# Routing of the second expert layer moved into the small attention, batch by batch

### What does this kernel compute?

```python
# _L1_ffn_ref, x is xn of the second layer
x = x + _layernorm(_attention(x, Wq, bq, Wk, bk, Wv, bv, Wo, bo), ln1_g, ln1_b)
probs = softmax(x @ gate_w + gate_b)             # 8 experts
top_v, top_i = top_k(probs, 2)
moe = sum_e combine[:, e] * (gelu(x @ W1[e] + b1[e]) @ W2[e] + b2[e])
x = x + _layernorm(moe, ln2_g, ln2_b)
# the second layer
s = _L1_attn_ref(xn, ...)                        # causal attention with a ghost term
x = x + s * silu(_L1_ffn_ref(xn, ...))
```

### Which lines change?

`layer1_route` is gone. Its work stands in the small attention: the output is normalised, joined and gated batch by batch, two to three steps behind the heads; the choice of experts, the places and the scatter run once per four batches (9 parts; the first has three batches, the last one). The rows in SBUF keep the joined values for the last join, which no longer loads them. The causal weights are now loaded and split at the start of the causal attention. The loops of VectorE, ScalarE and GpSimd in the small attention are written out instead of looped; TensorE's loop stays. The short operations of the choice (`pick_first`, `pick_second`, `locate`) are spread over the slots of the steps with j = 2, 3 and 0; the excerpt shows their slots, not all operations.

```diff
             @block.gpsimd                                  # small_attention
...
+                def power(b):
+                    pool.wait_ge(stats_ready, b + 1)
+                    nc.gpsimd.tensor_tensor(z_std[:], z_stats[b % 2][:, :, 1], t["eps"][:].to_broadcast([P, 2]), ALU.add)\
+                        .then_inc(shifted_var, 1)
+                    pool.wait_ge(shifted_var, b + 1)
+                    wait(pool, normed, b - 1)
+                    nc.gpsimd.tensor_tensor(z_rstd[b % 2][:], z_std[:], exponent[:], ALU.pow).then_inc(rstd_ready, 1)
+
+                def join(b):
+                    tiles = row[:, 2 * b:2 * b + 2, 0:D]
+                    nc.gpsimd.tensor_tensor(tiles, tiles, over(b1[:], 2, 1), ALU.add).then_inc(x_shifted, 1)
+                    pool.wait_ge(normed, b + 1)
+                    nc.gpsimd.tensor_tensor(zn[b % 2][:], zn[b % 2][:], over(g1[:], 2, 1), ALU.mult).then_inc(scaled, 1)
...
+                    nc.gpsimd.tensor_tensor(zn[b % 2][:], tiles, zn[b % 2][:], ALU.add).then_inc(x1_ready, 1)
+                    pool.wait_ge(x1_ready, b + 1)
+                    nc.gpsimd.tensor_copy(tiles, zn[b % 2][:]).then_inc(x1_kept, 1)
...
+                def scatter(c, a, quarter):
+                    lo, hi = part_tiles(c)
+                    for u in range(max(lo, 4 * quarter), min(hi, 4 * quarter + 4)):
+                        pool.indirect_dma_start(d["rows1"], bass.IndirectOffsetOnAxis(slot[:, c, a, u:u + 1], 0),
+                                                row[:, part_base(c) + u, :], None).then_inc(scattered, 16)
+                        sent[0] += 1
...
-                by_fours(pool, N, step)
+                for m in range(N + 12):
+                    j = m % 4
                     if exists(m + 1):
                         split_max(m + 1, (j + 1) % 4)
                     if exists(m + 4):
                         split(m + 4, j)
+                    c = m // 4 - 2
+                    if 0 <= c < PARTS:
+                        if j == 0:
+                            label(c, 0)
+                            pool.wait_ge(routed, c + 1)
+                        if j == 2:
+                            label(c, 1)
+                        scatter(c, j // 2, j % 2)
+                    if exists(m - 2):
+                        power(m - 2)
+                        join(m - 2)
+                pool.wait_ge(scattered, 16 * sent[0])
...
             @block.vector                                  # small_attention
...
+                def statistics(b):
+                    dve.wait_ge(z_ready, b + 1)
+                    for i in range(2):
+                        last = nc.vector.bn_stats(z_parts[b % 2][:, i, :], zn[b % 2][:, i, :])
+                    last.then_inc(z_parted, 1)
+                    dve.wait_ge(z_parted, b + 1)
+                    for i in range(2):
+                        last = nc.vector.bn_aggr(z_stats[b % 2][:, i, :], z_parts[b % 2][:, i, :])
+                    last.then_inc(stats_ready, 1)
+
+                def normalise(b):
+                    dve.wait_ge(rstd_ready, b + 1)
+                    for i in range(2):
+                        last = nc.vector.tensor_scalar(zn[b % 2][:, i, :], zn[b % 2][:, i, :], z_stats[b % 2][:, i, 0:1],
+                                                       z_rstd[b % 2][:, i:i + 1], ALU.subtract, ALU.mult)
+                    last.then_inc(normed, 1)
...
                             if (g, k) == (1, 3) and exists(m - 2):
                                 output(m - 2)
                             if g in (2, 3) and k == 1 and exists(m - 1):
                                 divide(m - 1, g - 2)
+                            if (g, k) == (2, 0) and exists(m - 2):
+                                statistics(m - 2)
+                            if (g, k) == (2, 3) and exists(m - 2):
+                                normalise(m - 2)
+                            if (g, k) == (3, 2) and exists(m - 3):
+                                logits(m - 3)
+                            if j == 2 and 0 <= m // 4 - 1 < PARTS:
+                                pick_first(m // 4 - 1, 4 * g + k)
+                            if j == 3 and 0 <= m // 4 - 1 < PARTS:
+                                pick_second(m // 4 - 1, 4 * g + k)
+                            if j == 0 and 0 <= m // 4 - 2 < PARTS:
+                                locate(m // 4 - 2, 4 * g + k)
...
-                rounds(dve, step)
+                for m in range(N + 9):
+                    step(m, m % 4)
+                tile_table(nc, link, t, r, n_tiles, listed)
...
             @block.tensor                                  # small_attention
...
+                def turn_x(m, j):
+                    pe.wait_ge(x1_ready, m - 2)
...
+                    for r_ in range(2):
+                        last = nc.tensor.transpose(ps_m[:, r_ * P:(r_ + 1) * P], zn[(j + 1) % 2][:, r_, :], t["ident"][:])
+                    last.then_inc(xT_done, 1)
+
+                def gate(m, j):
+                    pe.wait_ge(xT_ready, m - 2)
+                    for r_ in range(2):
+                        last = nc.tensor.matmul(ps_m[:, r_ * EXPERTS:(r_ + 1) * EXPERTS],
+                                                xT[(j + 1) % 2][:, r_ * P:(r_ + 1) * P], gw[:], start=True, stop=True)
+                    last.then_inc(g_done, 1)
+
+                def counts(c):
+                    pe.wait_ge(chosen_ready, c)
+                    flat = chosen[:].rearrange("p t e -> p (t e)")
+                    nc.tensor.matmul(ps_m[:, T:T + 2 * PT * EXPERTS], t["before"][:], flat, start=True, stop=True)
+                    nc.tensor.matmul(ps_m[:, T + P:T + P + 2 * PT * EXPERTS], t["ones"][:], flat, start=True, stop=True)\
+                      .then_inc(counted, 1)
...
+                    if (g, k) == (2, 2) and exists(m - 3):
+                        turn_x(m, j)
+                    if (g, k) == (3, 1) and exists(m - 3):
+                        gate(m, j)
+                    if (g, k) == (3, 1) and j == 3 and not (isinstance(c, int) and c == 0):
+                        counts(c)
...
-def layer1_route(nc, t, d, a):
...
             @block.sync                                    # causal_attention
...
+                sp.dma_start(w[:], d["a_w"]).then_inc(w_in, 16)
                 load(0, 0)
                 load(1, 1)
-                close_regions(sp, d["rows1"], d["pads1"], t["ends1"], closed)
...
             @block.gpsimd                                  # causal_attention
...
-                for m in range(SCATTER_BATCHES):
-                    for p in range(HP):
-                        scatter(HP * m + p)
-                        normalise(m, p)
-                for m in range(SCATTER_BATCHES, N):
+                pool.wait_ge(w_hi_ready, 1)
+                nc.gpsimd.tensor_tensor(w_lo[:], w[:], w_hi[:], ALU.subtract).then_inc(w_lo_ready, 1)
+                for m in range(N):
                     for p in range(HP):
                         normalise(m, p)
-                pool.wait_ge(scattered, 32 * TILES)
...
             @block.scalar                                  # causal_attention
...
+                act.wait_ge(w_in, 16)
+                nc.scalar.activation(w_hi[:], w[:], ACT.Copy).then_inc(w_hi_ready, 1)
                 high_part(0, 0)
...
             @block.sync                                    # layer1_join
...
-                    if c < 2:
-                        sp.dma_start(x1[:, c % 2, :, :], rows("x1_rows", c)).then_inc(x1_in[c % 2], 16)
```

More of the change, by code:

```diff
@@ L31 @@
 CT = TILES // CHUNKS
+FOUR = 4
+PARTS = BATCH // FOUR + 1
+PT = 2 * FOUR
 N_STATE = 32
@@ L945, in by_fours, with in_fours, part_of, part_tiles @@
         step(m, m % 4)
+def in_fours(eng, count, more, step):
+    for m in range(4):
+        step(m, m, 0)
+    with eng.Fori(1, count // 4 - 1) as i:
+        for j in range(4):
+            step(4 * i + j, j, i)
+    for m in range(count - 4, count + more):
+        step(m, m % 4, m // 4)
+def part_of(b):
+    c = (b + 1) // FOUR
+    return c, 2 * (b - FOUR * c + 1)
+def part_tiles(c):
+    return 2 if c == 0 else 0, 2 if c == PARTS - 1 else PT
+def part_base(c):
+    return 2 * FOUR * c - 2
 PAIR_OF_ONES = 1.0 + 0x3F80 / 2 ** 23
@@ L998, in small_attention @@
         ps_q, ps_m = pb("ps_q", [P, 512], F32), pb("ps_m", [P, 512], F32)
+        row, slot, weight = t["row"], t["slot1"], t["weight1"]
+        g1, b1 = sb("ln1_g", [P, D], F32), sb("ln1_b", [P, D], F32)
+        gw, gb = sb("gw1", [P, EXPERTS], F32), sb("gb1", [P, EXPERTS], F32)
+        zn = many(2, sb, "zn", [P, 2, D], F32)
+        z_parts, z_stats = many(2, sb, "z_parts", [P, 2, 6], F32), many(2, sb, "z_stats", [P, 2, 2], F32)
+        z_std, z_rstd, exponent = sb("z_std", [P, 2], F32), many(2, sb, "z_rstd", [P, 2], F32), sb("exponent", [P, 2], F32)
@@ new lines, in small_attention @@
+        xT = many(2, sb, "x1T", [P, T], F32)
+        soft = many(2, sb, "soft", [P, PT, EXPERTS], F32)
```

(187 more changed lines are left out.)

219 lines of the change are left out of this document (34 added, 185 removed).

### Where does the old version spend its time?

How to read it: one execution, slowest core, us unless ns; L and a number is a source line. 1 busy time by engine, 2 the same in 40 slices (tenths; PEclk the granted TensorE clock), 3 DMA queues, 4 the chain that set the end, 5 groups by cost and what they waited for, 6 DMA issues and landing times. The chain is left out here.

```text
span 2647.9 us, 57230 instructions
## 1 busy us (share of the span) xinstructions
PE 2150.9 (81%) x17532; PEld 1599.8 (60%) x17532; DVE 1785.6 (67%) x5920; ACT 1331.2 (50%) x3879; POOL 1094.7 (41%) x1300
## 2 busy tenths in 40 slices
PE   3879522999999996459999999999999997999800
PEld 3479511455555553447777777777777776888800
DVE  6557473667776674667777777777777774555536
ACT  1123320466666665526666666666666664555422
POOL 1746532122222212136666666434334333555525
PEclk9989755699999998679999999999999998999955
DMA  6258644345554541210000000000000003777683
GB/s 135 69 167 238 185 141 38 37 55 56 54 57 53 56 47 45 64 32 23 21 22 21 21 21 22 11 4 5 5 4 4 4 2 118 209 209 202 190 235 89
DMA packets 176188, 196.45 MB, mean 74 GB/s; under 512 B 18096, under 2 KB 140080, under 8 KB 175664
## 3 DMA queue, kind: packets, MB, share of 16 engines
q1 hardware_dynamic: 162736, 167.48, 29.3%
q0 software_dynamic: 13312, 27.49, 2.9%
HBM read 120.46 MB, written 50.63 MB: 65 GB/s over the span
## 5 line engine op out<-in xcount | busy, mean ns | idle before, releaser
L1700 POOL TENSOR_TENSOR a_prob<-a_prob,a_rec 128x256 f32<-128x256 f32 (+1 forms) x512 | 411.8, 823 | 482.9 <-DVE a_rec L1815 482.9
L1737 ACT ACTIVATE a_prob<-a_prob,a_nmax 128x128 f32<-128x128 f32 (+1 forms) x1024 | 452.6, 444 | 279.3 <-DVE a_nmax L1802 279.3
L1207 DVE TENSOR_REDUCE f_nmax<-f_ps_s 128x2 f32<-128x512 f32 x512 | 338.7, 688 | 142.6 <-PE f_ps_s L1281 138.2
L1133 ACT ACTIVATE f_prob<-f_ps_t 128x512 f32<-128x512 f32 x512 | 299.8, 602 | 215.7 <-PE f_ps_t L1290 210.2
L1802 DVE CUSTOM_DVE_ANT_0 a_prob<-a_ps_s,a_future 128x128 f32<-128x128 f32 (+1 forms) x1024 | 304.1, 353 | 14.0 <-PE a_ps_s L1882 2.1
L673 POOL DMA_INDIRECT scratch_outs<-y,places x224 | 224.8, 1003 | 85.2 <-issue 81.9
L1894 PE MATMUL a_ps_t<-ident,a_prob 128*128 128x128 f32 x1536 | 233.8, 283 | 6.7 <-ACT a_probT L1746 4.0
L1882 PE MATMUL a_ps_s<-a_kT,a_qT 64*128 64x128 f32 (+1 forms) x2048 | 238.5, 351 | 0.0
L1281 PE MATMUL f_ps_s<-f_ks,f_qs 65*128 65x256 bf16 x1024 | 210.0, 289 | 29.9 <-DVE f_nmax L1207 18.3
L1290 PE MATMUL f_ps_t<-f_qs,f_ks 68*128 68x256 bf16 x1024 | 204.8, 283 | 24.8 <-DMA f_qs<-f_mT 19.8
L702 ACT ACTIVATE w_hi<-w 128x512 fp32r<-128x512 f32 x112 | 70.6, 631 | 299.7 <-DMA w<-in_w 299.1
(11 more groups left out here) (238 smaller groups left out, 4701.8 us busy)
## 6 DMA issues: line engine op xcount, KB each, us to landing
w<-in_w SPq DMA_DIRECT2D x112, 578.0 KB, 4.0
xr<-scratch_rows SPq DMA_DIRECT2D x112, 130.0 KB, 2.2
f_qs<-f_parts SPq DMA_DIRECT2D x192, 64.0 KB
f_ks<-f_parts SPq DMA_DIRECT2D x192, 64.0 KB
scratch_xnT<-xnT_b SPq DMA_DIRECT2D x16, 256.0 KB, 2.1
scratch_x_rows<-x SPq DMA_DIRECT2D x4, 1024.0 KB, 5.5
f_slab<-scratch_xnT SPq DMA_DIRECT2D x32, 128.0 KB, 2.1
scratch_x_rows<-row SPq DMA_DIRECT2D x4, 1024.0 KB, 5.0
```

What stands on the lines that cost most here:

```text
L1133: nc.scalar.activation(prob[g % 2][:, k, :], ps_t[h % 2][:], ACT.Exp).then_inc(exp_done, 1)
L1207: nc.vector.tensor_reduce(nmax[j % 2][:, :, h], ps_s[h % 2][:].rearrange("p (r k) -> p r k", r=2), AX_X, ALU.max, negate=True).then_inc(ma ...
L1700: last = nc.gpsimd.tensor_tensor(cols, cols, over(rec[p % 2][:, q, :], (q + 1) * P, 2), ALU.mult)
L1737: last = nc.scalar.activation(prob[p % 4][:, h, cols], prob[p % 4][:, h, cols], ACT.Exp, bias=nmax[p % 2][:, q, h:h + 1], scale=-1.0, accu ...
```

### How long did it take before?

| what | value |
|---|---|
| median of 3 runs | 2640.61 us (2624.31 to 2663.56) |
| profiled execution, its own time | 2649.83 us |
| span of the profile | 2647.9 us |
| TensorE (PE) busy over the span | 2150.9 us, 81% |
| VectorE (DVE) busy over the span | 1785.6 us, 67% |
| ScalarE (ACT) busy over the span | 1331.2 us, 50% |
| GpSimd (POOL) busy over the span | 1094.7 us, 41% |
| small attention, 600 to 700 us | PE 95.56, DVE 72.42, ACT 64.56, POOL 23.54 us; clock 1.00 |
| routing, 1040 to 1150 us | PE 36.02, DVE 74.85, ACT 39.96, POOL 23.20 us; clock 0.64 |
| causal attention, 1400 to 2100 us | PE 689.66, DVE 553.20, ACT 436.53, POOL 347.40 us; clock 1.00 |

### What did the forecast say?

TensorE was taken as the limit in the small attention, only two heads ahead of VectorE. The terms -113 - 5 + 33 + 15 + 70 + 40 + 20 gave +60, about 2700 us; predicted 2695 us, range 2635 to 2750.

### Faster or slower?

The kernel now needs 6.4% more time.

The changed kernel takes 2814.24 us (2796.38 to 2822.83), the kernel before 2633.64 us in the runs beside it: a ratio of 1.0644, 95% interval 1.058 to 1.0707 (the two medians alone would give 1.0686). It is slower by 6.4%. The profiled execution took 2821.17 us with a span of 2819.4 us.

What follows compares the result with a forecast made beforehand.

Steps and rivals of the forecast that it cites:

- a stall of about 3 us in some 26 batches: Small attention: VectorE waits for GpSimd's power behind four scatters, stopping TensorE; about 3 us each, 70 us over 26 batches.
- The length of a batch: Small attention, where TensorE is the limit with its order fixed: a batch takes about 16.5 us.
- the added work: TensorE, small attention: two transposes, two gate matmuls and a quarter of the counts per batch, about 1 us, 33 in all.
- the crowding of VectorE: Small attention: the added VectorE work crowds some heads, 15 us.
- The removed stage: Routing, from the last output addition at 1037.1 to the last table row at 1150.3: 113 us leave the path.
- The tail of picks and scatters: Behind the last batch of the small attention: the picks, then 20 scatters one after another, about 40 us.
- The causal weights: No longer prepared under the routing: load about 10, high part 2.8, low part 6.7, together 20 us.
- the last join: The join loses one load, a gain of perhaps 5 us.
- +118 us in the heads: Small attention: the sum's terms 33 for added TensorE work, 15 for crowding and 70 for the stall.
- -58 elsewhere: Outside the heads: the sum's terms -113 for routing, -5 for the join, +40 for the tail, +20 for causal weights.

### Why was the prediction wrong?

**What held.** The prediction was that GpSimd, which issues four scatters before it raises the variance to its power, makes VectorE wait in the middle of a step, and that TensorE stops behind VectorE because there are only two score buffers. That is what the trace shows: 23 waits of VectorE, 87.3 us in all, and with the power moved ahead of the scatters two waits and 5.1 us. The forecast priced this at 70 us, and that is also what TensorE stood still: in the stretch of the heads (from the first maximum of the small attention to the last) it was idle for 92.3 us (777.8 - 685.5) in the changed kernel and for 21.9 us (559.9 - 538.0) with the power moved, 70.4 us less. That the two numbers meet is partly luck. The forecast had a stall of about 3 us in some 26 batches, which would be 78 us and not 70, and the times that it was read from (655.9 and 659.4 us) are 3.5 us apart. Measured were 17 stops of TensorE at this place, 2.5 to 5.3 us long. The length of a batch, read as 16.5 us, was about 17 us in the kernel before; no term hangs on it.

**The step that failed: a wait was priced by its length.** The sum counted the pause of TensorE and nothing behind it. Behind a pause of 4.7 us TensorE ran at the lower of its two levels, 1.2 instead of 2.4 GHz, for some 13 us although it was hardly idle there: pairs of matmuls took 0.63 us instead of 0.38, groups of eight 1.08 instead of 0.64. So it went, for 12 to 15 us, behind twelve of the sixteen pauses from 640 us on; behind the other four it lasted 43 us and more, into the next batch. Why the clock came back so late there stays open. Then the next pause took it down again. This is the main cause of the result: for the same 4756 matmuls TensorE was busy for 685.5 us, and for 538.0 us with nothing changed but the place of the power's two short operations on GpSimd. The lower clock cost 147.6 us, the pauses themselves 70.4 us, together the 218 us by which the stretch of the heads (777.8 us) exceeds that of the kernel with the power moved (559.9 us). With them the change takes 2814 us; without them it took 2599 us, 1.8% less than the kernel before (ratio 0.9822, 0.9748 to 0.9896).

The Trainium skill, page "TensorE: Matmul & The Clock Gate", section "HAM oscillation — how this bites in real kernels", describes a kernel in which a wait in every tile takes the clock down anew each time, so that the way back is paid at every tile. The traces here agree: each of the sixteen pauses from 640 us on was followed by the lower level, and the granted clock over the heads was 0.73 with these pauses and 0.94 without.

That TensorE's pause is the cause, and not the added work, was shown from two sides. A wait of the same kind built into the kernel before, with no matmul added (2781.87 us in one execution, beside 2643.7), made TensorE busy for 621.8 instead of 524.9 us in the heads, with 4570 matmuls in both, and lengthened them by 138.6 us, of which 41.7 us are idle time. And in the changed kernel with the pauses filled by repeated matmuls VectorE still waited 87.3 us, but the kernel's own matmuls took about 561 us, by estimate, instead of 685.5. A shorter filling, which left pauses of 2.1 to 2.9 us, gained nothing (2831.65 us).

**The added work was set too dear.** Two transposes, two gate matmuls and a share of the counts per batch were priced at 33 us and the crowding of VectorE at 15. With the power moved the heads took 6.6 us more than before (559.9 against 553.3): TensorE was busy for 13.1 us more and idle for 6.5 us less. The forecast added 1 us per batch as if none of it lay in gaps and as if each matmul cost its shown length; 13.1 us over 32 batches is 0.4 us per batch. The granted clock over the heads was 0.94 against 0.93 before, so a part of the added work may be hidden in that. How much is overlap between matmuls was not tried.

**The removed stage and its price were nearly right.** 113 us of routing left the path, and from the last output addition to the first projection of the causal attention it was 116.5 us before and 72.5 us after: 44 us gained, where the forecast had 53 (113 less 40 and 20). The tail of picks and scatters was set at 40 us and took 51.3. The forecast counted 20 scatters in it, and there were 31; at about 1.27 us from one to the next the eleven more are 14 us, which is more than the miss. The causal weights were set at 20 us and took 20.8, with some luck: their load took 6.5 us instead of 10, but 4.4 us passed before it was issued. For the last join 5 us were expected; the stretch behind the causal attention, the experts and the join, lost 14.7 us, which was not taken apart.

**The sum.** Forecast were +118 us in the heads and -58 elsewhere; measured are +224.5 and -53. The 106.5 us missed in the heads are the clock's 147.6 us, reduced by 41 us of added work that was set too high (48 us set, 6.6 measured).

### What carries over to other kernels?

A wait that stops TensorE in every round is priced by its length and by the matmuls behind it at half the clock: here 70 us of pauses cost 148 us more. Where a short operation that others wait for shares an in-order queue with long ones that nobody waits for, it goes first. When a stage is dissolved into another, check each small hand-over against the moment at which its reader stands there, and look at the clock row, not only at the busy share: it was 81% in both kernels.

### What did the runs show of the hardware?

TensorE's clock fell behind quite short pauses: behind 2.2 us with the wait put into the kernel before, behind 2.3 us with the pauses filled in part, and behind a single pause of 1.9 us in the kernel with the power moved (0.83 in the 20 us around it, 1.00 in the others between 640 and 1000 us). In the kernel before it fell behind pauses of 1.47 and 1.49 us (0.90 from 800 to 820 us, 0.83 from 920 to 940), while nine pauses of 0.95 to 1.32 us in the same 360 us left it at 1.00. It came back late: in the changed kernel 12 to 15 us after most pauses and 43 us and more after four, with TensorE working almost without a gap.

A short VectorE operation stood behind a long one of GpSimd. The subtraction that makes the low part of the slab takes 0.42 us as a rule (median of 32), but 5.95 us at the start of the causal attention, where it began 1 us after GpSimd's 6.65 us subtraction of the weights and ended 0.3 us after it; in the kernel before, none of the 32 took longer than 0.43 us. The Trainium skill, page "SBUF — State Buffer", section "🔬 SBUF: two separate sides", says that a VectorE operation with two inputs in SBUF and a GpSimd operation that reads SBUF lock a shared pair of ports against each other for a whole instruction. The trace agrees with these 5.95 us.
